# Self-attention softmax: sums taken by VectorE over the scores' rows and scaled by GpSimd, in place of sums on TensorE

### What is the reference?

```python
def self_attention(batch, W_qkv, u_qkv, sigma_qkv, W_proj, u_proj, sigma_proj):
    b, n, d = batch.shape          # 128, 64, 128
    h, hd = 16, 8
    qkv = sn_dense(batch, W_qkv, u_qkv, sigma_qkv)
    q, k, v = jnp.split(qkv, 3, axis=-1)
    q, k, v = (split_heads(q), split_heads(k), split_heads(v))
    att = jnp.einsum('bhqd,bhkd->bhqk', q, k) * hd ** (-0.5)
    causal = jnp.tril(jnp.ones((n, n), dtype=jnp.float32))
    att = jnp.where(causal[None, None] == 0, big_neg, att)
    att = jax.nn.softmax(att, axis=-1)
    x = jnp.einsum('bhqk,bhkd->bhqd', att, v)
    x = x.transpose(0, 2, 1, 3).reshape(b, n, d)
    return sn_dense(x, W_proj, u_proj, sigma_proj)

x = layernorm(x + self_attention(x, ...))
x = layernorm(x + cross_attention(ctx, x, ...))
x = layernorm(x + experts(x, ...))
```

### Which lines change?

The softmax's sums are taken by VectorE from the exponentials, tokens on partitions, as a reduction of 128x1024 to 128x16, and inverted there (128x16 where it was 128x128). GpSimd then multiplies the 128x1024 probabilities by these, in place, and only then does TensorE turn them. The eight matmuls with the blocks of ones are gone, and the head outputs are copied from PSUM by ScalarE where VectorE scaled them. The probabilities have three buffers where they had two. The order of the steps on each engine is another, and the shifts between them too.

```diff
--- before.py
+++ after.py
@@ -307,11 +307,11 @@
 
 
         v_blocks = [sb(f"v_blocks{p}", [P, 2, 4, 4, 2 * HD]) for p in range(2)]
-        ones_blocks = sb("ones_blocks", [P, 4, 2 * HD])
-        probs = [sb(f"probs{p}", [P, HEADS, SEQ]) for p in range(2)]
+        probs = [sb(f"probs{p}", [P, HEADS, SEQ]) for p in range(3)]
         probs_t = sb("probs_t", [P, 8, P])
         top = sb("top", [P, HEADS])
-        inv = sb("inv", [P, P])
+        total = sb("total", [P, HEADS])
+        inv = sb("inv", [P, HEADS])
         heads_out_t = sb("heads_out_t", [P, DIM])
         resid = sb("resid", [P, DIM])
         stats = sb("stats", [P, 6])
@@ -337,7 +337,9 @@
         turned = sem("a_turned")
         turned_copied = sem("a_turned_copied")
         pv_done = sem("a_pv_done")
-        heads_scaled = sem("a_heads_scaled")
+        summed = sem("a_summed")
+        normalised = sem("a_normalised")
+        heads_copied = sem("a_heads_copied")
         projected = sem("a_projected")
         resid_done = sem("a_resid_done")
         stats_done = sem("a_stats_done")
@@ -352,7 +354,6 @@
         scores_ps = bank[:, 1:5, 0:4 * SEQ]
         turned_ps = bank[:, 5:7, :]
         pv_ps = bank[:, 7, 0:P]
-        sums_ps = bank[:, 7, P:2 * P]
         projected_ps = bank[:, 4, 4 * SEQ:4 * SEQ + DIM]
         block = stack.enter_context(nc.Block())
 
@@ -383,8 +384,8 @@
             def scores(n, r):
 
                 if r.real():
-                    wait(pe, shifted, r.t + 3 if r.at(3).real() else PAIRS)
-                    pe.wait_ge(heads_scaled, r.t + 1)
+                    wait(pe, shifted, r.t + 4 if r.at(4).real() else PAIRS)
+                    pe.wait_ge(heads_copied, r.t + 1)
                     wait(pe, resid_done, r.t)
                     nc.tensor.matmul(projected_ps, heads_out_t[:, :], w_self[:, 3 * DIM:4 * DIM],
                                      start=True, stop=True).then_inc(projected, 1)
@@ -409,11 +410,11 @@
 
                 if not n.real():
                     return
-                pe.wait_ge(exp_done, n.t + 1)
+                pe.wait_ge(normalised, n.t + 1)
                 wait(pe, turned_copied, n.t)
                 for c in range(8):
                     last = nc.tensor.transpose(turned_ps[:, c // 4, (c % 4) * P:(c % 4 + 1) * P],
-                                               probs[n.slot][:, 2 * c:2 * c + 2, :].rearrange("p h k -> p (h k)"),
+                                               probs[n.t % 3][:, 2 * c:2 * c + 2, :].rearrange("p h k -> p (h k)"),
                                                ident[:, :])
                 last.then_inc(turned, 1)
 
@@ -443,28 +444,23 @@
                     return
                 pe.wait_ge(turned_copied, n.t + 1)
                 pe.wait_ge(v_spread, 2 * (n.t + 1))
-                wait(pe, heads_scaled, n.t)
+                wait(pe, heads_copied, n.t)
 
                 for b in range(2):
                     for e in range(2):
                         for j in range(4):
-                            nc.tensor.matmul(pv_ps[32 * j:32 * j + 32, SEQ * b:SEQ * b + SEQ],
-                                             v_blocks[n.slot][:, b, j, 2 * e:2 * e + 2, :].rearrange("p c r -> p (c r)"),
-                                             probs_t[:, 2 * j + e, SEQ * b:SEQ * b + SEQ], start=(e == 0),
-                                             stop=(e == 1), skip_group_check=True)
-                for e in range(2):
-                    for j in range(4):
-                        last = nc.tensor.matmul(sums_ps[32 * j:32 * j + 32, :],
-                                                ones_blocks[:, 2 * e:2 * e + 2, :].rearrange("p c r -> p (c r)"),
-                                                probs_t[:, 2 * j + e, :], start=(e == 0), stop=(e == 1),
-                                                skip_group_check=True)
+                            last = nc.tensor.matmul(pv_ps[32 * j:32 * j + 32, SEQ * b:SEQ * b + SEQ],
+                                                    v_blocks[n.slot][:, b, j, 2 * e:2 * e + 2, :]
+                                                    .rearrange("p c r -> p (c r)"),
+                                                    probs_t[:, 2 * j + e, SEQ * b:SEQ * b + SEQ], start=(e == 0),
+                                                    stop=(e == 1), skip_group_check=True)
                 last.then_inc(pv_done, 1)
 
             def step(s):
+                values(s.at(-1))
+                turn(s)
+                scores(s.at(3), s.at(-1))
                 qkv(s.at(2))
-                values(s.at(1))
-                scores(s.at(3), s)
-                turn(s.at(2))
             steps(step)
 
         @block.scalar
@@ -514,19 +510,27 @@
                                                                              x=8, c=2, e=2)[:, :, :, e, :],
                                          ACT.Copy).then_inc(v_spread, 1)
 
+            def copy_heads(n):
+                if not n.real():
+                    return
+                act.wait_ge(pv_done, n.t + 1)
+                wait(act, projected, n.t)
+                nc.scalar.activation(heads_out_t[:, :], pv_ps, ACT.Copy).then_inc(heads_copied, 1)
+
             def exps(n):
                 if not n.real():
                     return
                 act.wait_ge(shifted, n.t + 1)
-                nc.scalar.activation(probs[n.slot][:, :, :], probs[n.slot][:, :, :], ACT.Exp).then_inc(exp_done, 1)
+                nc.scalar.activation(probs[n.t % 3][:, :, :], probs[n.t % 3][:, :, :], ACT.Exp).then_inc(exp_done, 1)
 
             def step(s):
-                norm(s.at(-3))
-                v_copy(s)
-                turn_copy(s)
-                q_copy(s.at(3))
-                exps(s.at(1))
-                spread(s.at(3))
+                v_copy(s.at(-1))
+                exps(s)
+                norm(s.at(-4))
+                turn_copy(s.at(-2))
+                spread(s.at(2))
+                q_copy(s.at(2))
+                copy_heads(s.at(-2))
             steps(step)
 
         @block.gpsimd
@@ -544,19 +548,23 @@
                 pool.wait_ge(rstd_done, n.t + 1)
                 nc.gpsimd.tensor_tensor(mean_shift[:, :], nmean[:, :], rstd[:, :], ALU.mult).then_inc(mean_shift_done, 1)
 
+            def normalise(n):
+                if not n.real():
+                    return
+                pool.wait_ge(inv_done, n.t + 1)
+                nc.gpsimd.tensor_tensor(probs[n.t % 3][:, :, :], probs[n.t % 3][:, :, :],
+                                        inv[:, :].rearrange("p (h k) -> p h k", k=1).broadcast_to([P, HEADS, SEQ]),
+                                        ALU.mult).then_inc(normalised, 1)
+
             def step(s):
-                scale(s.at(-2))
+                normalise(s.at(-4))
+                scale(s.at(-6))
             steps(step)
 
         @block.vector
         def _(dve):
             for p in range(2):
                 nc.vector.memset(v_blocks[p][:, :, :, :, :].rearrange("p a b c d -> p (a b c d)"), 0.0).then_inc(zeroed, 1)
-            nc.vector.memset(ones_blocks[:, :, :].rearrange("p a b -> p (a b)"), 0.0).then_inc(zeroed, 1)
-            dve.wait_ge(zeroed, 3)
-            for e in range(2):
-                nc.vector.memset(ones_blocks[SEQ * e:SEQ * e + SEQ, 0:4:3, HD * e:HD * e + HD], 1.0).then_inc(zeroed, 1)
-            dve.wait_ge(zeroed, 5)
 
             heads = scores_ps.rearrange("p j (g k) -> p j g k", g=4)
 
@@ -570,7 +578,7 @@
                 if not n.real():
                     return
                 dve.wait_ge(projected, n.t + 1)
-                dve.wait_ge(scores_done, n.t + 4 if n.at(3).real() else PAIRS)
+                dve.wait_ge(scores_done, n.t + 5 if n.at(4).real() else PAIRS)
                 dve.wait_ge(row_loaded[n.slot], 16 * (n.turn + 1))
                 wait(dve, normed, n.t)
                 nc.vector.tensor_tensor(resid[:, :], x_row[n.slot][:, :], projected_ps, ALU.add).then_inc(resid_done, 1)
@@ -579,9 +587,9 @@
                 if not n.real():
                     return
                 dve.wait_ge(top_done, n.t + 1)
-                wait(dve, turned, n.t - 1)
+                wait(dve, turned, n.t - 2)
                 nc.vector.tensor_tensor(
-                    probs[n.slot][:, :, :].rearrange("p (j g) k -> p j g k", g=4), heads,
+                    probs[n.t % 3][:, :, :].rearrange("p (j g) k -> p j g k", g=4), heads,
                     top[:, :].rearrange("p (j g k) -> p j g k", g=4, k=1).broadcast_to([P, 4, 4, SEQ]),
                     ALU.subtract).then_inc(shifted, 1)
 
@@ -598,27 +606,28 @@
                 wait(dve, mean_shift_done, n.t)
                 nc.vector.bn_aggr(mv[:, :], stats[:, :]).then_inc(mv_done, 1)
 
+            def sum_heads(n):
+                if not n.real():
+                    return
+                dve.wait_ge(exp_done, n.t + 1)
+                wait(dve, inv_done, n.t)
```

(28 more changed lines are left out.)

### What did one profiled run look like?

How to read it: one execution, slowest core, us unless ns; L and a number is a source line. 1 busy time by engine, 2 the same in 40 slices (tenths; PEclk the granted TensorE clock), 3 DMA queues, 4 the chain that set the end, 5 groups by cost and what they waited for, 6 DMA issues and landing times.

```text
span 1906.0 us, 51539 instructions
## 1 busy us (share of the span) xinstructions
PE 1795.5 (94%) x14762; PEld 1335.8 (70%) x14762; DVE 1699.3 (89%) x7655; ACT 1476.4 (77%) x4486; POOL 1279.3 (67%) x2139
## 2 busy tenths in 40 slices
PE   5999999599999999999999999999999999999962
PEld 3777777477777777777777777777777777777731
DVE  4888888326999999999999999999999999999997
ACT  3888888477888887888888888878888888888742
POOL 3122221246788888888888888888888888888763
PEclk8999999799999999999999999999999999999975
DMA  4222222000010000111011111011111111110000
GB/s 115 55 56 57 58 58 55 20 6 20 24 26 24 24 22 21 33 27 31 24 28 29 31 26 28 25 27 28 26 27 29 29 26 27 25 30 22 22 23 18
DMA packets 121182, 61.01 MB, mean 32 GB/s; under 512 B 73201, under 2 KB 112497, under 8 KB 120901
## 3 DMA queue, kind: packets, MB, share of 16 engines
q1 hardware_dynamic: 79942, 29.93, 6.1%
q0 software_dynamic: 40960, 27.78, 6.0%
HBM read 227.03 MB, written 4.19 MB: 121 GB/s over the span
## 4 chain that ended last, share of the span: by engine, by line
PE 76%; DVE 2%; issue 1%; ACT 1%; POOL 1%; DMA 0%; SPq 0%; DVEq 0%; POOLq 0%; ACTq 0%
PE bank L848 15%; PE bank L832 13%; PE bank L884 12%; PE bank L875 12%; PE bank L866 11%; PE bank L858 6%; PE bank L843 3%; PE bank L910 1%; PE bank L893 1%; PE bank L815 1%; PE bank L901 1%; DVE bank L1392 1%; PE bank L819 0%; POOL rows L1152 0%; DVE bank L1436 0%
## 5 line engine op out<-in xcount | busy, mean ns | idle before, releaser
L1152 POOL DMA_INDIRECT rows<-in_table,index x512 | 534.6, 1044 | 146.9 <-issue 143.8
L1010 ACT ACTIVATE xprobs<-bank,ntop 128x128 f32<-128x128 f32 x1024 | 357.4, 361 | 0.6 <-DVE ntop L1193 0.6
L1139 POOL TENSOR_TENSOR xprobs<-xprobs,xinv 128x512 f32<-128x512 f32 x256 | 265.9, 1039 | 104.0 <-DVE xinv L1201 97.2
L832 PEld LDWEIGHTS bank<-kv_t,fold_a 128*128 128x128 f32 x2048 | 261.7, 194 | 81.8 <-issue 77.6
L848 PE MATMUL bank<-kv_t,xq_t 128*128 128x128 f32 x2048 | 298.2, 289 | 0.0
L884 PE MATMUL bank<-fold_g,ex_t 128*128 128x512 f32 x512 | 275.8, 621 | 17.0 <-DVE row_hit L1276 11.0
L832 PE MATMUL bank<-kv_t,fold_a 128*128 128x128 f32 x2048 | 278.6, 280 | 2.0 <-ACT xq_t L1000 1.6
L848 PEld LDWEIGHTS bank<-kv_t,xq_t 128*128 128x128 f32 x2048 | 249.3, 192 | 30.9 <-issue 0.4
L866 PE MATMUL bank<-xprobs_t,kv 128*128 128x512 f32 x512 | 263.1, 596 | 0.0
L1392 DVE SCALAR_TENSOR_TENSOR bank<-rows,lin_g,bank 128x256 f32<-128x256 f32 x512 | 245.7, 480 | 0.5
L1019 ACT ACTIVATE xprobs_t<-bank 128x512 f32<-128x512 f32 x256 | 153.2, 598 | 114.3 <-PE bank L858 114.3
(11 more groups left out here) (167 smaller groups left out, 3772.2 us busy)
## 6 DMA issues: line engine op xcount, KB each, us to landing
x_t<-in_xT SPq DMA_DIRECT2D x128, 64.0 KB, 2.1
rows<-in_table,index POOLq DMA_INDIRECT x512
xqk_t<-in_xT SPq DMA_DIRECT2D x64, 64.0 KB, 2.9
x_row<-in_x SPq DMA_DIRECT2D x64, 64.0 KB, 2.3
c_row<-in_ctx SPq DMA_DIRECT2D x128, 32.0 KB
result<-result SPq DMA_DIRECT2D x64, 64.0 KB, 1.5
factors<-in_wq_t SPq DMA_DIRECT2D x1, 512.0 KB, 4.9
factors<-in_wk_t SPq DMA_DIRECT2D x1, 512.0 KB, 6.2
```

Source lines behind the costliest of these rows:

```text
L832: last = nc.tensor.matmul(q_ps[:, h * P:(h + 1) * P], fold_a[:, 4 * c + h, :], x_tokens, start=True, stop=True)
L1010: nc.scalar.activation(probs[u % 2][:, i, :], scores_ps[u % 2][:, i * P:(i + 1) * P], ACT.Exp, bias=ntop[u % 2][:, i:i + 1], accum_out=tot ...
L1139: nc.gpsimd.tensor_tensor(probs[u % 2][:, :, :], probs[u % 2][:, :, :], inv[u % 2][:, :].rearrange("p (i k) -> p i k", k=1).broadcast_to([ ...
L1152: nc.gpsimd.indirect_dma_start(out=rows[n.slot][:, h, :], out_offset=None, in_=table, in_offset=bass.IndirectOffsetOnAxis(ap=index[n.slot] ...
```

### How long did it take before?

| | before |
|---|---|
| measured time, median of 3 | 1907.74 us (1907.01 to 1908.51) |
| the profiled execution's own time | 1907.7 us |
| its span in the profile | 1906.0 us |
| busy in 40 to 340 us (300 us) | PE 285.9, VectorE 250.7, ScalarE 255.9, GpSimd 60.3 us |
| granted TensorE clock in 40 to 340 us | 1.00 |
| pairs passed in 150 to 300 us | 31 (4.84 us for each) |
| VectorE, one pair: maxima, shift, reciprocal | 1.225, 1.214, 0.957 us |
| VectorE, one pair: residual, head scaling, moments, aggregate | 0.277, 0.283, 0.283, 0.182 us |
| ScalarE, one pair: k blocks (4), exponential, turned copy | 1.12, 1.06, 1.02 us |
| ScalarE, one pair: v blocks (2), norm, q copy | 0.56, 0.50, 0.28 us |

### What happened to the run time?

The edit saved 1.2% of the run time.

The kernel after takes 1884.91 us (median of 4 runs, 1881.87 to 1887.83) where the kernel before took 1907.38 us beside it; the ratio is 0.9884, with a 95% interval of 0.9865 to 0.9904. The profiled execution took 1884.87 us and its span is 1883.1 us.

What follows compares the result with a forecast made beforehand. A two-period chain from turn to turn, 9.25 to 9.4 us, was to bound a pair at 4.62 to 4.7 us, saving 9 to 14 us over some 62 pairs, against about 3 us at the ends: 1899 us, range 1886 to 1912.

Steps and rivals of the forecast that it cites:

- The main cause: Self-attention, TensorE: full at 286 of 300 us busy; the change takes away the matmuls by ones, 0.62 us a pair.
- one wait, of up to 0.34 us, for ScalarE's v copies: Self-attention, TensorE: its only wait, ahead of q, k and v, up to 0.34 us.
- the chain from turn to turn: Self-attention, projection through maxima, shift, sums and GpSimd's scaling to the turn: 9.25 to 9.4 us over two periods.
- the loop through these copies: Self-attention, q, k, v by the k and q copies and new head copy to projection and scores: about 4.45 us.
- The terms for single operations: Self-attention, each pair: VectorE's new sums 1.2 us, GpSimd's scaling of 1024 columns 1.9 to 2.05 us.
- The later start, by one step of the pipeline: Self-attention pipeline: one step deeper, costing about 3 us at its ends.
- ScalarE's 4.4 us a pair: Self-attention, ScalarE: gains a 0.28 us copy and is then busy about 4.4 us in each pair.
- The way to the slower side: GpSimd's scaling takes 2.5 us or more, or slows VectorE: pair 4.95 us, kernel about 1916 us; slower, chance 0.16.

### Why the direction was right and the size too small

The forecast was 1899 us, between 1886 and 1912 us, as the self-attention's step for a pair would fall from 4.84 us to 4.62 to 4.7 us. The kernel went from 1907.4 to 1884.9 us, and a pair took 4.46 us from maxima to maxima.

- **The main cause: TensorE was nearly full, and the matmuls by ones are gone from it. Right.** With them put back into the kernel after, and read by nobody, it took 1899.1 us; with them alone taken out of the kernel before, it took 1893.7 us in place of 1908.0. They are worth about 14 us of the 22.5 us in either order (12 and 14 us by the ratios), 0.2 us for each pair though they took 0.62 us, as loops of waits stand close behind. But TensorE was less full than the forecast had it, which named one wait, of up to 0.34 us, for ScalarE's v copies: from 150 to 300 us the kernel before waits there also for the load of the pair's input, in 4 of 31 pairs and by up to 0.5 us. And with the same matmuls in the new order a pair took 0.18 us less.
- **The other 8 to 9 us were not named in the forecast as a gain of their own.** It went straight to the new step by a chain, so they are no term that it left out. The new lists of steps take the mean step between norms from 4.76 to 4.58 us with the ones' matmuls in place (4.57 us with the work moved too), and from 4.57 to 4.37 us without them. The wait ahead of q, k and v, 0.20 us a pair in the kernel before and 0.44 us with the ones' matmuls alone out of it, is gone in the kernel after; no run changes that place alone, so this cause is argued. The new order alone gained nothing in total time (ratio 1.0001, 0.9991 to 1.0011): with the sums left on TensorE the projection came a pair later, and the first norm started 3.2 us later than in the kernel with the work moved and the ones' matmuls still there, and the last one 3.7 us later. The ratios of these two kernels are 10 us apart; the profiles show 5.2 us, 3.7 us until the last norm and 1.5 us behind it, and the rest stays open. So the moved work adds at least part of its share by a shorter pipeline; the mean steps, 4.58 and 4.57 us, show no faster pair.
- **The step that failed is the sum of the chain from turn to turn.** It said 9.25 to 9.4 us over two periods: projection until maxima 1.65, maxima to the end of the shift 2.5, moments and aggregate 0.5, sums 1.2, reciprocal and handovers 0.3, scaling 1.9 to 2.05 and 0.15 to hand over, turn 1.05. The trace after has, start to start, 1.55, 2.47, 0.42, 1.23, 0.33, 1.97 and 0.93: 8.90 us. The chain was the right one and has no slack: an operation that moved the scaling back by 0.50 us made two periods 9.41 us long and cost 16.8 us. But the sum was 0.35 to 0.5 us too long, 0.17 to 0.25 us a pair, and over 63 pairs that is 11 to 16 us, the size of the 14 us between 1899 and 1884.9 us.
- **Where the terms were too long: they held waits of the old order, or the length of a row where the next one starts before it ends.** The turn's row is 1.09 us long, but the projection starts 0.93 us behind its start. The turn starts 0.07 us behind the end of the scaling, where 0.15 us were put down. Moments and aggregate took 0.52 us until the reciprocal in the kernel before, where the reciprocal stood behind the ones' matmuls, and 0.42 us until the sums in the kernel after. The projection's two matmuls lasted 0.49 us in the row of before, 0.39 us in the kernel after, where they follow right behind the turn; their weight loads start there at 211.35 us, while the turn (210.53 us, 1.09 us long) still runs. In the kernel with the scaling, the exponential and the sums cut and the norm moved, where the projection waited for the shift, it is 0.49 us again and 1.65 us until the maxima. The Trainium skill, "TensorE: Matmul & The Clock Gate", section "Step-by-step: what each phase is for", says that TensorE pulls weight loads ahead of matmuls in flight; the trace agrees.
- **A second chain of the same 8.90 us was missed, and this cost the forecast nothing: luck, as the two are of one length.** It runs from norm to norm, by the turned copy that stands behind the norm in ScalarE's list. With GpSimd's scaling cut from 1.90 to 0.41 us the kernel took 1886.9 us, and with ScalarE's and VectorE's work cut too 1885.4 us; with the norm moved behind the turned copy alone it took 1885.8 us, and with all of this 1872.3 us. In that last kernel a pair took 4.26 us, with the same copies of k, q and the head outputs, so the loop through these copies, which the forecast put at about 4.45 us, is not longer than 4.26 us.
- **The terms for single operations were right**: the sums 1.20 us (1.2 forecast), the scaling 1.90 us (1.9 to 2.05). The later start, by one step of the pipeline, was forecast at 3 us, and the first norm starts 3.3 us later. ScalarE's 4.4 us a pair stands against 4.28 us in the trace (192.2 of 200 us, times 4.46).
- **The way to the slower side did not come.** GpSimd's 1.90 us operation doesn't slow VectorE beside it: its maxima and its shift took 1.225 and 1.214 us before, and 1.224 and 1.217 us after. The Trainium skill, "GPSIMD Engine Reference", section "Key points", names contention between the two for VectorE's two-port modes and for two inputs from SBUF; the maxima and the shift here read f32 from PSUM, and the trace agrees.

### What carries over to other kernels?

- Work of 0.62 us a pair left the engine that was nearly full, and the gain from it ended at 0.2 us, at the next loop of waits. Write down the loops that span two or more periods too, link by link, from start to start, and take the links from stretches where they follow without a wait: the projection's row was 0.49 us long behind a wait and 0.39 us without one. Here about 0.1 us in each of four links of the two-period chain made the miss of 0.17 to 0.25 us in a pair's step.
- Two chains of one length hide each other. Shortening one showed nothing here; lengthening it by a known amount shows whether it is tight, and a list of waits whose entry only moves to another place shows the second one.
- A strict list of steps is a link as well: a step that waits holds back all behind it, and an engine busy for 96% of the time need not be what sets the period.

### What did the runs show that I had not expected?

- ScalarE and VectorE were both busy for 96% of the self-attention, and taking 17 and 22 us from them, in 200 us, left the time as it was.
- The kernels' parts behind the self-attention are the same program, yet took from 1545.5 to 1550.8 us in the ten profiles, and the longest went with the lowest granted TensorE clock in that part.
- GpSimd's multiplication with one operand broadcast took 0.41 us for 128x128 and 1.90 us for 128x1024, 1.67 us for each further 1000 columns (1.49 us over 896).
- The head outputs' copy, 0.31 us long in its row, holds ScalarE's next operation back by only 0.16 us where nothing is waited for: it starts at 206.64 us and the v copies at 206.80 us.
